# Causal multi-head attention in two stages: scores made twice, the second time with keys on partitions and less the maximum, in 32-row TensorE tiles

### What does this kernel compute?

```python
# layer 0; layernorm(x) is the query, the context is key and value
q = rope(split_heads(x @ Wq.T + bq)); k = rope(split_heads(ctx @ Wk.T + bk))
v = split_heads(ctx @ Wv.T + bv)
scores = einsum('bhqd,bhkd->bhqk', q, k) / 4
# heads 0-3 see k <= q; heads 4-15 see q - 62 <= k <= q
attn = softmax(where(head_mask, -inf, scores))
x = x + (einsum('bhqk,bhkd->bhqd', attn, v) reshaped) @ Wo.T + bo
# layer 2: q, k, v = bf16 matmuls with bf16 biases, cast to float32; mask = causal & (mask > 0)
```

### Which lines change?

The class `Attention` is replaced by `TurnedAttention`, and the loop over batches with its barriers by one straight pipeline over 64 pairs of heads. For pair p TensorE makes the scores with queries on partitions, and VectorE takes the maxima (float32: mask and maximum in one operation whose result is written beside the query; bf16: the mask is added by a matmul, and a reduction over two heads is split into two bf16 parts). The queries with the maxima are turned a second time. Three steps later, for pair r = p - 3, the scores are made again with keys on partitions and less the maximum, since a further row of the operands holds it; a matmul adds the mask, one exponential reads both heads from PSUM, and its result is the moving operand of the value matmuls of four heads, each with an output tile of 32 partitions. These outputs are copied and turned on TensorE before they are divided by their sums. Scores of float32 are now float32 matmuls of 16 or 17 rows. In heads 4 to 15 of layer 0, a quarter of the score columns is skipped. The rows of p and of r lie in different 32-row tiles, and their matmuls alternate.

```diff
+class TurnedAttention:
+    H, D, HP, G = 16, 16, 32, 4
+    CHUNKS, PAIRS = H // G, H // 2
+    LAG = 3
...
+        self.first, self.second = (self.D + 1, self.D + 3) if rounded else (self.D, self.D + 1)
+        self.q_rows = [s.sb(f"q_rows{i}", [P, 2, self.H, self.HP], self.dt) for i in range(2)]
+        self.k_rows = s.sb("k_rows", [P, 2, self.H, self.HP], self.dt)
+        self.v_rows = [s.sb(f"v_rows{i}", [P, 2, self.H, self.HP]) for i in range(3)]
+        self.qT, self.qmT = (s.sb(n, [P, self.CHUNKS, SEQ], self.dt) for n in ("qT", "qmT"))
+        self.kT = [s.sb(f"kT{i}", [P, self.CHUNKS, SEQ], self.dt) for i in range(2)]
+        self.masked = s.sb("masked", [P, 2, CAUSAL3])
+        self.peak = s.sb("peak", [P, 2, self.H])
+        self.probsT = s.sb("probsT", [P, 2, self.G, CAUSAL3])
+        self.oU = s.sb("o_unscaled", [P, 2, SEQ])
+        self.rsum = s.sb("rsum", [P, self.H])
+        self.o_rows = s.sb("o_rows", [P, 2, 2, self.H // 2, self.D], self.dt)
...
+    def reach(self, h):
+        return SEQ if self.rounded or h < 4 else 3 * P // 2
+    def skip(self, h):
+        return 0 if self.rounded or h < 4 else P // 2
...
+    def flip_again(self, nc, pe, n, bank, ident):
+        b, c = divmod(n, self.CHUNKS)
+        if self.rounded:
+            pe.wait_ge(self.max_split, n + 1)
+        else:
+            pe.wait_ge(self.max_taken, self.G * (n + 1))
+        for t in range(2):
+            src = self.q_rows[b % 2][:, t, c * self.G:(c + 1) * self.G, :].rearrange("p h d -> p (h d)")
+            ins = nc.tensor.transpose(bank[:, t * P:(t + 1) * P], src, ident[:])
+        ins.then_inc(self.again_turned, 1)
+    def keep_again(self, nc, act, n, bank):
+        act.wait_ge(self.again_turned, n + 1)
+        if n >= self.CHUNKS:
+            act.wait_ge(self.less_max, 2 * (n - self.CHUNKS + 1))
+        nc.scalar.copy(self.qmT[:, n % self.CHUNKS, :], bank[:, 0:SEQ]).then_inc(self.again_kept, 1)
+    def scores(self, nc, pe, p, r, C):
+        if p is not None:
+            b, c, first = self.place(p)
+            half = c * self.halves // self.CHUNKS
+            pe.wait_ge(self.queries_kept, b * self.halves + half + 1)
+            pe.wait_ge(self.keys_kept, b * self.halves + half + 1)
+        if r is not None:
+            rb, rc, rfirst = self.place(r)
+            pe.wait_ge(self.again_kept, r // 2 + 1)
+            if r:
+                pe.wait_ge(self.exp_done, r)
+        for j in range(2):
+            if p is not None and p:
+                pe.wait_ge(self.max_taken, 2 * p if self.rounded else 2 * p - 1 + j)
+            for t in range(2):
+                if p is not None:
+                    at = slice((first + j) % self.G * self.HP, (first + j) % self.G * self.HP + self.first)
+                    lo = self.skip(first + j) if t else 0
+                    ins = nc.tensor.matmul(self.psS[:, j, t * P + lo:P + 2 * t * P], self.qT[at, c, t * P:(t + 1) * P],
+                                           self.kT[b % 2][at, c, lo:(t + 1) * P], start=(t == 0 or not self.rounded), stop=not self.rounded,
+                                           skip_group_check=True)
+                    if t and not self.rounded:
+                        ins.then_inc(self.scores_done, 1)
+                if r is not None:
+                    at = slice((rfirst + j) % self.G * self.HP, (rfirst + j) % self.G * self.HP + self.second)
+                    reach = self.reach(rfirst + j)
+                    to, tokens = (slice(reach, reach + P), slice(P, SEQ)) if t else (slice(0, reach), slice(0, reach))
+                    nc.tensor.matmul(self.psM[:, j, to], self.kT[rb % 2][at, rc, t * P:(t + 1) * P],
+                                     self.qmT[at, rc, tokens], start=(t == 0), stop=False, skip_group_check=True)
+        if p is not None and self.rounded:
+            for j in range(2):
+                nc.tensor.matmul(self.diagonal(self.psS, j), C["minus_ident_bf"][:], spread(C["causal"][:, 0:P], 1, [P, 2, P]),
+                                 start=False, stop=True, skip_group_check=True).then_inc(self.scores_done, 1)
+        if r is not None:
+            for j in range(2):
+                if self.reach(rfirst + j) == SEQ:
+                    ins = nc.tensor.matmul(self.diagonal(self.psM, j), C["minus_ident_bf" if self.rounded else "ident_bf"][:],
+                                           spread(C["causal_turned"][:], 1, [P, 2, P]), start=False, stop=True,
+                                           skip_group_check=True)
                 else:
+                    ins = nc.tensor.matmul(self.psM[:, j, 0:self.reach(rfirst + j) + P], C["ident_bf"][:],
+                                           C["window_turned"][:], start=False, stop=True, skip_group_check=True)
+            ins.then_inc(self.less_max, 1)
+    def diagonal(self, bank, j):
+        return bank[:, j, :].rearrange("p (x c) -> p x c", c=SEQ)[:, :, 0:P]
+    def maxima(self, nc, dve, link, p, C):
+        b, c, first = self.place(p)
+        if self.rounded:
+            dve.wait_ge(self.scores_done, 2 * p + 2)
+            for t, (lo, hi) in enumerate(((0, P), (P, CAUSAL3))):
+                ins = nc.vector.tensor_reduce(self.peak[:, t, first:first + 2], self.psS[:, :, lo:hi], AX_X, ALU.max)
+            if p % 2 == 0:
+                ins.then_inc(self.max_taken, 2)
+                return
+            ins.then_inc(self.max_taken, 2)
+            dve.wait_ge(self.max_taken, 2 * p + 2)
+            hs = slice(c * self.G, (c + 1) * self.G)
+            high, low = (self.q_rows[b % 2][:, :, hs, self.D + i] for i in (1, 2))
+            link(nc.vector.tensor_copy(high, self.peak[:, :, hs]))
+            nc.vector.tensor_tensor(low, self.peak[:, :, hs], high, ALU.subtract).then_inc(self.max_split, 1)
+        else:
+            for j in range(2):
+                h = first + j
+                dve.wait_ge(self.scores_done, 2 * p + j + 1)
+                if p:
+                    dve.wait_ge(self.max_taken, 2 * p - 1 + j)
+                for t, (lo, hi) in enumerate(((0, P), (P + self.skip(h), CAUSAL3))):
+                    ins = nc.vector.tensor_tensor_reduce(self.masked[:, j, lo:hi], self.psS[:, j, lo:hi],
+                                                         C["causal" if h < 4 else "window"][:, lo:hi], 1.0, -MASKED,
+                                                         ALU.add, ALU.min,
+                                                         accum_out=self.q_rows[b % 2][:, t, h, self.D:self.D + 1])
                 ins.then_inc(self.max_taken, 1)
+    def exponentials(self, nc, act, r):
+        b, c, first = self.place(r)
+        n, j = r // 2, r % 2 * 2
+        act.wait_ge(self.less_max, r + 1)
+        if n >= 2:
+            act.wait_ge(self.pv_done, n - 1)
+        width = self.reach(first) + P
+        nc.scalar.activation(self.probsT[:, n % 2, j:j + 2, 0:width], self.psM[:, :, 0:width], ACT.Exp,
+                             scale=1.0 / self.D ** 0.5 if self.rounded else -1.0).then_inc(self.exp_done, 1)
+    def values(self, nc, pe, n):
+        b, c = divmod(n, self.CHUNKS)
+        pe.wait_ge(self.exp_done, 2 * n + 2)
+        if c == 0:
+            pe.wait_ge(self.v_ready, 2 * (b + 1))
+        if n:
+            pe.wait_ge(self.o_kept, n)
         for t in range(2):
+            for j in range(self.G):
+                h = c * self.G + j
+                reach = self.reach(h)
+                out = self.psO[j * self.HP:(j + 1) * self.HP, P:SEQ] if t else self.psO[j * self.HP:(j + 1) * self.HP, 0:reach]
+                probs = self.probsT[:, n % 2, j, reach:reach + P] if t else self.probsT[:, n % 2, j, 0:reach]
+                ins = nc.tensor.matmul(out, self.v_rows[b % 3][:, t, h, :], probs, start=(t == 0), stop=(t == 1),
+                                       skip_group_check=True)
+        ins.then_inc(self.pv_done, 1)
+    def keep_values(self, nc, act, n):
+        act.wait_ge(self.pv_done, n + 1)
+        if n >= 2:
+            act.wait_ge(self.o_turned, n // 2)
+        nc.scalar.copy(self.oU[:, n % 2, :], self.psO[:, 0:SEQ]).then_inc(self.o_kept, 1)
+    def turn_values(self, nc, pe, n, bank, ident):
+        pe.wait_ge(self.o_kept, 2 * n + 2)
+        for i in range(2):
+            for t in range(2):
+                ins = nc.tensor.transpose(bank[:, i * SEQ + t * P:i * SEQ + (t + 1) * P], self.oU[:, i, t * P:(t + 1) * P],
+                                          ident[:])
+        ins.then_inc(self.o_turned, 1)
...
+        STATS, APPLY, TURN_X, QUERIES, VALUES_KEYS = -10, -9, -8, -7, (-6, -5)
+        BY_POSITION_Q, BY_POSITION_K = (-5, -4), (-3, -2)
+        FLIP_Q, FLIP_K = ((-2,), (-1,)) if rounded else ((-2, 0), (-1, 2))
+        NORMALISE, TURN_O, OUT = (9, 13), 14, 21
+        FIRST, LAST = STATS, N + PAIRS
...
+            @block.tensor
+            def _(pe):
+                ring = Ring(psA, readers)
+                for step in range(FIRST, LAST + 1):
```

(239 more changed lines are left out.)

626 lines of the change are left out of this document (199 added, 427 removed).

### What did one profiled run look like?

One profiled execution on the slowest core, in us unless ns is written; L12 is line 12 of the kernel. 1 busy time (PEld: TensorE's weight loads), 2 busy tenths in 40 slices (PEclk: granted clock), 3 DMA queues, 4 the chain that ended last, 5 costly groups with the idle time before them and its releaser, 6 DMA issues. The chain is left out here.

```text
span 2632.4 us, 39353 instructions
## 1 busy us (share of the span) xinstructions
PE 1969.1 (75%) x12782; PEld 1621.9 (62%) x12782; DVE 1599.5 (61%) x4614; ACT 1253.7 (48%) x2784; POOL 651.5 (25%) x518
## 2 busy tenths in 40 slices
PE   3999948884654448995688769767886968669997
PEld 2887847783442226664455547645655756569997
DVE  3777655563567755555576745467765532478886
ACT  1666714561114437664465533356553323246764
POOL 1000003773540010000333301053320111125653
PEclk9999967897876769897799979889997989779999
DMA  2000015784100010000000000100000011357774
GB/s 82 9 4 8 4 49 160 190 195 110 40 20 0 0 32 9 8 8 35 36 1 1 1 35 0 37 1 1 1 1 34 0 39 32 118 170 229 215 226 94
DMA packets 51249, 147.29 MB, mean 56 GB/s; under 512 B 10520, under 2 KB 25248, under 8 KB 47008
## 3 DMA queue, kind: packets, MB, share of 16 engines
q1 hardware_dynamic: 33440, 121.35, 13.5%
q0 software_dynamic: 17664, 24.13, 5.4%
HBM read 124.48 MB, written 20.97 MB: 55 GB/s over the span
## 5 line engine op out<-in xcount | busy, mean ns | idle before, releaser
L381 ACT ACTIVATE x_probs<-x_masked,x_negmax 128x128 f32<-128x128 f32 (+1 forms) x512 | 204.1, 449 | 37.8 <-DVE x_negmax L401 37.2
L1650 PE MATMUL f_bank<-f_x_high,f_weights_high 128*128 128x256 f32 x690 | 206.0, 299 | 10.2 <-DVE f_weights_low L1773 5.5
L1773 DVE TENSOR_TENSOR f_weights_low<-f_weights_raw,f_weights_high 128x1024 fp32r<-128x1024 f32 (+2 forms) x115 | 171.3, 1491 | 69.2 <-ACT f_weights_high L1692 68.5
L1650 PE MATMUL f_bank<-f_x_low,f_weights_high 128*128 128x256 f32 x690 | 201.7, 292 | 0.0
L1650 PE MATMUL f_bank<-f_x_high,f_weights_low 128*128 128x256 f32 x690 | 201.0, 291 | 0.0
L525 ACT ACTIVATE a_probs<-a_masked,a_negmax 128x128 f32<-128x128 f32 (+1 forms) x256 | 113.4, 444 | 121.7 <-DVE a_negmax L513 121.7
L1541 POOL DMA_INDIRECT f_rows_got<-rows,f_source x92 | 136.7, 1485 | 128.5 <-DVE f_target L1857 86.5
L375 ACT COPY x_probsT<-x_probs_turned 128x384 f32<-128x384 f32 x256 | 121.3, 474 | 79.1 <-PE x_probs_turned L348 77.0
L401 DVE CUSTOM_DVE_ANT_0 x_masked<-x_scores,all_causal 128x128 f32<-128x128 f32 x320 | 100.3, 354 | 79.9 <-PE x_scores L334 55.0
L1692 ACT CAST f_weights_high<-f_weights_raw 128x1024 fp32r<-128x1024 f32 (+2 forms) x115 | 145.2, 1264 | 6.5 <-DMA f_weights_raw<-in_L_experts 5.4
L348 PE MATMUL x_probs_turned<-all_ident,x_probs 128*128 128x128 f32 x768 | 140.5, 294 | 7.9 <-ACT x_probs L381 7.9
(11 more groups left out here) (447 smaller groups left out, 6035.9 us busy)
## 6 DMA issues: line engine op xcount, KB each, us to landing
f_weights_raw<-in_L_experts SPq DMA_DIRECT2D x23, 1408.0 KB, 6.5
f_weights_raw<-in_L_experts SPq DMA_DIRECT2D x23, 768.0 KB, 5.8
f_weights_raw<-in_L_experts SPq DMA_DIRECT2D x23, 514.0 KB, 3.8
f_weights_raw<-in_L_experts SPq DMA_DIRECT2D x23, 512.0 KB, 5.1
x_ctxT<-in_ctxT SPq DMA_DIRECT2D x36, 256.0 KB, 2.7
f_wqkv<-in_L_wqkv SPq DMA_DIRECT2D x3, 1536.0 KB, 6.4
rows<-f_ln_out SPq DMA_DIRECT2D x8, 512.0 KB, 2.7
w_ffn_weights<-in_L_ffn SPq DMA_DIRECT2D x4, 768.0 KB, 4.4
```

Of the source, the lines that this page charges most:

```text
L381: ins = nc.scalar.activation(self.prow[:, step % 2, a:b], self.masked[:, step % 2, a:b], ACT.Exp, scale=-1.0, bias=self.negmax[:, t, step: ...
L1650: ins = nc.tensor.matmul(bank[:, f % 2 * BLOCK:(f % 2 + 1) * BLOCK], a[b % 2][:, at:at + P], m[:, b % 2, k, :], start=(k == 0 and i == 0), ...
L1773: nc.vector.tensor_tensor(wL[b % 2][:, columns], raw[b % 2][:, columns], wH[b % 2][:, columns].bitcast(F32), ALU.subtract).then_inc(sem["w ...
```

### How fast was the old version?

| | before |
|---|---|
| median of 3 runs | 2637.33 us |
| profiled execution, its own time | 2634.2 us |
| its span in the profile | 2632.4 us |
| instructions | 39353 |
| PE / PEld busy | 1969.1 us (75%) / 1621.9 us (62%) |
| DVE / ACT / POOL busy | 1599.5 us (61%) / 1253.7 us (48%) / 651.5 us (25%) |

### Did it help?

The kernel now needs 4.9% less time.

The changed kernel takes 2506.76 us, median of 4 runs (2503.60 to 2514.11), against 2636.73 us (4 runs) for the kernel before: ratio 0.9514, interval 0.9497 to 0.9531, 130 us less. The prediction was 2521 us, 2465 to 2590.

What follows compares the result with a forecast made beforehand. TensorE was taken to bound both changed attention stages. Savings of 32 us (float32), 72 us (bf16) and 12 us (fill, drain and loop ends) sum to 116 us less, so 2521 us, range 2465 to 2590.

Steps and rivals of the forecast that it cites:

- The three transposes of probabilities go: Both attention stages: removing the three transposes of probabilities frees the 0.33 us a head for which they hold TensorE.
- Overlapping tiles: TensorE matmuls in small tiles overlap: float32 0.67 us of scores, 0.2 to 0.3 of values a head; bf16 0.3 and 0.25.
- Work saved on TensorE: Per head, 1.15 against 1.3 us in float32 and 0.8 against 1.3 in bf16: 2.5 and 8 us a batch.
- The unbroken pipeline fills idle time: Running batches without a break fills another 1.5 us a float32 batch; some idle filled takes bf16 from 8 to 9 us.
- A loop from scores to maxima to the next scores: Bf16 stage: this loop, some 2.5 us a pair, becomes the limit, near 22 us a batch.
- Fill, drain and loop ends: Filling and draining of the pipeline and the loop ends were to give 12 us of the saving.
- Sum: Float32 stage 32 us, bf16 stage 72 us and the ends 12 us: 116 us less in all.
- The strongest way to the other side: 32-row and 32-column tiles hardly overlap: first stage 90 us more, second 15 less, 2710 us; slower in all 0.09.

### Why was the prediction right?

The main cause of the 130 us: TensorE, which was busy 92% and 91% of the steady batches of the two attention stages, has 136.4 us less to do (1969.1 to 1832.7 us busy), while its idle time stays at 663 to 669 us. Three things make it less, each tried by taking it back alone. Score matmuls overlap in 32-row tiles: sent through the whole array, the kernel took 2583.1 us instead of 2506.8, 64 us more in the float32 stage and 10 in the bf16 stage. Value matmuls overlap in 32-column tiles: sent through all columns, it took 2583.6 us, 39 and 36 us more. The transposes of probabilities are gone: with as many put back it took 2536.5 us, 3.1 and 23.5 us more. Together that is more than 130 us, since the change also adds a second making of the scores, mask matmuls and further turnings. The float32 stage rests on the scores, without whose overlap it would end 22 us later than before the change; in the bf16 stage values and transposes weigh most.

**The three transposes of probabilities go, 0.33 us a head.** Right, but for 128 heads, 42 us, the float32 stage gave only 3.1 us back when they returned, and the bf16 stage 23.5.

**Overlapping tiles: 0.67 us of float32 scores and 0.2 to 0.3 us of values a head.** The mechanism held; the scores were mis-sized, since the price came from two 64-row tiles. Four 32-row tiles take 0.39 us a head (0.78 a pair), 2.8 times as fast as the same columns through the whole array (2.19 us a pair); the values take 0.20 us. The bf16 scores, taken at 0.3, are 0.14. The Trainium skill, "TensorE: Matmul & The Clock Gate", section "Measured speedup vs the span model", has 3.07 times for four row tiles of 512 columns; the float32 blocks here, of 128 to 192 columns a matmul, come to 2.8 and the shorter bf16 blocks to 2.3 (0.65 to 0.28 us).

**Work saved on TensorE: 2.5 us a float32 batch and 8 us a bf16 batch.** Too small: 5.5 and 12.5 us.

**The unbroken pipeline fills idle time, 1.5 and 1 us a batch.** This step failed: idle time rose, from 2.9 to 3.8 us a float32 batch and from 3.0 to 4.3 us a bf16 batch. In the float32 stage more than half of it is one gap of up to 3 us in most batches, in which TensorE waits for VectorE's addition to x (13.8 of 24.8 idle us from 65 to 265 us). Behind each such gap the granted clock fell from 1.00 to 0.50 for some 4 to 10 us; over the stage it went from 1.00 in the kernel before to 0.89. Forty-two microseconds of added transposes made these waits shorter (7.3 us) and cost the stage 3.1 us, with the clock at 0.98. So the waits and the clock gave back a part of what the saved work was worth. The new schedule does need to be unbroken: with four empty steps between batches it took 2607.2 us, TensorE's busy time 88 us longer for the same matmuls and the clock at 0.79 and 0.76. How much of those 100 us is clock, lost overlap or draining stays open.

**A loop from scores to maxima to the next scores limits the bf16 stage to about 22 us a batch.** The limit is near (20.4 us), the loop is another. With half the columns reduced the time stayed, 2504.6 us. TensorE's waits there, 24.6 of 25.0 idle us, end with a copy of ScalarE's: exponential (0.81 us), then the copy of the turned queries (0.37 us) or of the keys, then the next scores. This was read, not tried.

**Fill, drain and loop ends, 12 us.** The steady batches explain 8 x 4.6 + 8 x 11.2 = 126 us, so these ends are worth about 4 us.

**Sum.** 116 us forecast (32, 72 and 12 for the ends), 130 measured: 42 in the float32 stage and 88 in the bf16 stage, ends included. The float32 batch came out near, 4.6 us for a forecast 4, by two errors that cancelled: 3 us too little saved work, and 2.4 us too much hope of filled idle time. That nearness is luck; the overlap that carries the whole forecast is not. The strongest way to the other side, tiles that hardly overlap and 2710 us, did not happen; with the scores alone kept from overlapping it was 2583 us, with the values alone 2584 us.

### What carries over to other kernels?

Where TensorE is over 90% busy and heads are narrow, it can pay to compute the scores again rather than turn the probabilities: a second making of the scores in tiles that interleave with the first is nearly free (alone 0.76 us, both 0.78 us in the float32 stage). The price holds only while partners from two stages of the pipeline are in flight together. After such a change look for the longest gap of TensorE in a batch and at the granted clock behind it: in the float32 stage waits of up to 3 us were followed by 4 to 10 us at half the clock.

### What did the runs show of the hardware that was not expected?

In the float32 stage the mean granted clock was 0.89 with TensorE 88% busy after the change, 0.98 at 95% busy with transposes added, and 1.00 at 92% in the kernel before; 42 us of added transposes cost 3.1 us. Busy share alone does not give the clock. With the batches apart TensorE was 94% busy at 0.79, since slower matmuls fill the time themselves; and in the bf16 stage it went from 91% to 79% busy while the clock stayed at 0.90 and 0.91. In the float32 stage the falls stand behind single gaps: 1.05 us busy of the 4 us from 160 to 164 us, then a clock of 0.50 to 172 us.
